# Expert routing in parts beside the attention, second-layer weights per tile, passes of 31 and 15 tiles

## The chip, the core and the metric

The kernel runs on one core of a Trainium2 chip. A core has TensorE (PE, matrix products), VectorE (DVE), ScalarE (ACT), GpSimd (POOL) and SyncE (SP, which here only starts transfers). Matrix products are written to PSUM, everything else is kept in SBUF; large arrays lie in HBM and come by DMA. The engines run their own instruction streams and wait for each other by semaphores. The metric is the device time in microseconds.

## The reference, cut to what matters

x has the shape (4, 1024, 128). The first layer adds a causal attention (16 heads of 64, keys and values from a latent of 32). The second layer is an attention without mask, followed by eight experts of which each row uses two:

```
x = x + layernorm(causal_attention(layernorm(x)))
x = x + layernorm(ffn(layernorm(x)))

def ffn(x):                                   # H = 16 heads of HD = 8, E = 8, K = 2, FF = 512
    q, k, v = x @ Wq + bq, x @ Wk + bk, x @ Wv + bv      # q and k with rotary embedding
    attn = softmax(q @ k.T / sqrt(HD))                   # no mask
    x1 = layernorm(x + (attn @ v) @ Wo + bo) * g1 + be1
    gate_probs = softmax(x1 @ Wg + bg)
    topk_p, topk_i = top_k(gate_probs, K)
    comb = one_hot(topk_i) * topk_p / sum(topk_p)        # summed over K
    h = gelu(x1 @ W1 + b1)                               # for each expert, 128 -> 512, by erf
    y = h @ W2 + b2                                      # for each expert, 512 -> 128
    return layernorm(x1 + sum(comb * y)) * g2 + be2
```

## The kernel before, in words

`build` (L120) runs five stages one after the other, each a block in which every engine has its own instruction list: `prepare_first`, `attend` (the causal attention), `prepare_second`, `attend_full` (the attention without mask) and `experts`. An engine leaves a block only when all engines have ended it.

**`attend_full` (L1023).** A group is one batch and four heads, 16 groups in all; each takes its 1024 queries in two halves and its 1024 keys in eight tiles. That makes 256 steps. In a step TensorE computes the scores of four heads (L1194), two units of products from which only row maxima are taken (L1165), and multiplies the probabilities of the step before with the values (L1207). The maxima run 22 units ahead. VectorE reduces each unit (1024 columns, L1277), ScalarE computes four exponentials (L1257). At step n % 8 == 2 TensorE also transposes the raw output of the last half (`turn_raw`, L1183), and VectorE divides it and puts it into the resident tile `y2`; at n % 8 == 5 it transposes a half's maxima (`turn_max`). Units, `turn_max` and `turn_raw` share two PSUM banks, `ps_m`. Their order is written out ahead of time in a list `queue`; item w uses bank w % 2, and `wait_bank(w)` holds TensorE until item w - 2 has been taken by its reader. GpSimd has nothing to do in this stage beyond its first memsets; SP loads the operands of the group two further on.

**`experts` (L1626).** It has a front (routing), 46 tiles, and a back.

- The front of a batch, in units of half a batch of four tiles of 128 rows: TensorE transposes `y2` (L2308), multiplies with Wo (L2314); VectorE adds the input and measures mean and variance (L1991); ScalarE takes the root (L2232), VectorE scales (L2002), GpSimd applies g1 and be1 (L1915) and had added the bias before (L1898). TensorE transposes again (L2321) and computes the logits (L2329). VectorE's `gate_logits`, `gate_choose` and `gate_slots` (L2007 to L2078) find the two experts, their weights and, with the help of a product that counts earlier rows (`rank`, L2336), the slot of each row in its expert's region. `make_plan` (L2104) works out which expert each tile belongs to. GpSimd's `send` (L1903) writes the rows into `slots` in HBM, 16 indirect DMAs for a batch (L1911).
- The tiles. `HALVES` = 2 passes of `TPH` = 23 tiles of 256 slots, a pass for two batches. The fronts of batches 0 and 1 run in `opening`, before any tile; those of batches 2 and 3 are hung between the tiles of the first pass (`hooks`, L1819). For tile n SP loads the slots seven tiles ahead (`load_tile`, L1832; it waits at L1840 for the scatter of tile n - 8, and the first of a pass for all sends of that pass), TensorE transposes, ScalarE and VectorE split the rows in two parts, VectorE copies the expert's first-layer weights from a resident tile (`stage_w1`, L2141), TensorE computes the hidden layer (L2399), ScalarE the gelu, and TensorE the second layer (`project`, 16 passes, L2409) with second-layer weights that VectorE copied from the resident `w2` (`stage_w2`, L2147). VectorE multiplies with the weight (`take_y`, L2162), and GpSimd scatters the result to `pairs` in HBM (L1938).
- The back of half a batch (a window): SP loads `pairs` and the stage's input (`load_pairs`, L1846), which waits for all scatters of the pass. VectorE sums (`back_sum`, L2166, on top of a base of x1 and the bias product L2361), normalises and adds (`back_norm`, `back_output`), SP stores. The four windows of the first pass are hung between tiles of the second at `BACK_STARTS`; the last four follow the last tile (`closing`).

The rows not written by `send` are written as empty by ScalarE during the causal attention (`blank_slots`, L885): four DMAs from `blank`.

The main loop of TensorE in `experts` shows what a tile is queued behind:

```
            for n in range(N):
                if n + 2 < N:
                    turn(n + 2)
                if n + 1 < N:
                    hidden(n + 1)
                front(hooks(n)[0])
                project(n)
```

## Time and profile before

| what | value |
|---|---|
| median of three runs | 2225.73 us (2223.27 to 2231.54) |
| profiled execution | 2225.14 us |
| its span | 2223.2 us |
| busy PE, PEld | 1779.1 us (80%), 936.1 us (42%) |
| busy DVE, ACT, POOL | 1616.2 us (73%), 1101.5 us (50%), 765.5 us (34%) |

PE is TensorE's products and PEld its weight loads, which run beside them. The shares are means over five stages that have different limits, so they don't say which engine sets the time of any one stage. In the 40 slices of the span, PE stands at 9 tenths from slice 21 to 32 and falls to 5 and 9, 4 and 8 tenths behind it:

```profile
## 2 busy tenths in 40 slices
PE   5748899999989995663899999999999963594880
DVE  2458889889898982574888888888888815373676
POOL 0005768777876885013000000000000005567441
```

### The profile page before, as it was taken

The page shows a single profiled execution, that of the slowest core. Times are in us where ns is not written, and L with a number is a line of the kernel's source. Part 1 is how long each engine was busy: PE and PEld are TensorE (multiplying, and loading weights), DVE is VectorE, ACT ScalarE, POOL GpSimd, SP SyncE. Part 2 cuts the span into 40 slices and gives each one's busy share as a digit, 9 for nine tenths or more (in the row PEclk, how much of TensorE's full clock was granted, in tenths as well). Part 3 has the DMA queues.
Part 4 walks back from the last instruction along what each step waited for, and adds up shares of the span by engine and source line. Part 5 has one row for each costly group of instructions (what it writes and reads, how often), then busy time and mean ns, then how long its engine had stood idle before and what let it go on. Part 6 is the DMA issues. An engine that isn't in the chain of part 4 may idle for free. (4 is left out here: it accounts for less than half of the span.)

```text
span 2223.2 us, 31695 instructions
## 1 busy us (share of the span) xinstructions
PE 1779.1 (80%) x10318; PEld 936.1 (42%) x10318; DVE 1616.2 (73%) x3518; ACT 1101.5 (50%) x2148; POOL 765.5 (34%) x771
## 2 busy tenths in 40 slices
PE   5748899999989995663899999999999963594880
PEld 3324454445545441541333333333333323584770
DVE  2458889889898982574888888888888815373676
ACT  2214444545444452110577777777777751362560
POOL 0005768777876885013000000000000005567441
PEclk8768999999998996875899999999999995697985
DMA  6662452827246202474000011000110010222222
GB/s 198 224 172 63 100 105 49 169 57 137 59 108 112 49 16 71 151 267 166 25 25 25 25 39 34 25 25 25 33 40 25 1 61 30 59 61 63 75 85 77
DMA packets 123103, 174.06 MB, mean 78 GB/s; under 512 B 17736, under 2 KB 87854, under 8 KB 122561
## 3 DMA queue, kind: packets, MB, share of 16 engines
q1 hardware_dynamic: 81536, 144.72, 22.5%
q10 hardware_dynamic: 36416, 18.90, 5.3%
q0 software_dynamic: 4992, 8.48, 1.2%
q8 instruction: 81, 1.33, 0.3%
q14 instruction: 78, 0.63, 0.1%
HBM read 89.58 MB, written 83.72 MB: 78 GB/s over the span
## 5 line engine op out<-in xcount | busy, mean ns | idle before, releaser
L1277 DVE TENSOR_REDUCE f_part_max<-f_ps_m 128x2 f32<-128x1024 f32 x512 | 602.0, 1219 | 149.0 <-PE f_ps_m L1165 146.4
L1257 ACT ACTIVATE f_probs<-f_ps_s 128x512 f32<-128x512 f32 x1024 | 529.1, 604 | 183.4 <-PE f_ps_s L1194 183.4
L905 ACT ACTIVATE a_probs<-a_ps_s 128x512 f32<-128x512 f32 (+1 forms) x608 | 317.2, 575 | 360.2 <-PE a_ps_s L772 186.8
L628 POOL TENSOR_TENSOR a_sums<-a_sums,a_probs 128x512 f32<-128x512 f32 (+3 forms) x384 | 375.1, 1010 | 2.9 <-ACT a_probs L905 2.8
L1194 PE MATMUL f_ps_s<-f_q,f_k 64*128 64x512 f32 x1024 | 353.6, 473 | 10.9 <-ACT f_probs L1257 6.9
L722 PE MATMUL a_ps_w<-a_one,a_many 96*128 96x512 f32 (+3 forms) x768 | 270.9, 412 | 54.9 <-DMA a_one<-k1h 21.7
L1194 PEld LDWEIGHTS f_ps_s<-f_q,f_k 64*128 64x128 f32 x1024 | 142.2, 185 | 338.1 <-ACT f_probs L1257 257.0
L768 PE MATMUL a_ps_s<-a_many,a_one 97*128 97x512 f32 (+1 forms) x608 | 269.7, 465 | 7.7 <-ACT a_probs L905 4.2
L1207 PE MATMUL f_ps_o<-f_probs,f_v 128*32 128x512 f32 x2048 | 273.6, 606 | 0.0
L1894 POOL IOTA e_rows<- 128x32 int32 x2 | 0.3, 186 | 783.8 <-POOLq L1052 783.8
L929 DVE CUSTOM_DVE_ANT_0 a_masked<-a_ps_w,strip_q 128x384 f32<-128x384 f32 (+3 forms) x512 | 224.3, 484 | 38.0 <-PE a_ps_w L722 37.8
L1165 PE MATMUL f_ps_m<-f_k,f_q 63*128 63x512 f32 x1024 | 182.4, 430 | 38.2 <-DMA f_k<-k2h 31.0
L722 PEld LDWEIGHTS a_ps_w<-a_one,a_many 96*128 96x128 f32 x768 | 161.9, 212 | 109.0 <-DVE a_part_max L934 46.8
L934 DVE TENSOR_REDUCE a_part_max<-a_ps_w 128x1 f32<-128x512 f32 x256 | 165.9, 683 | 27.2 <-PE a_ps_w L722 22.1
L768 PEld LDWEIGHTS a_ps_s<-a_many,a_one 97*128 97x128 f32 x608 | 121.9, 203 | 148.1 <-ACT a_probs L905 72.9
L790 PE MATMUL a_ps_o<-a_probs,a_v 128*32 128x512 f32 (+3 forms) x1536 | 170.6, 517 | 0.2 <-ACT a_probs L905 0.2
L628 DVE TENSOR_TENSOR a_sums<-a_sums,a_probs 128x512 f32<-128x512 f32 (+3 forms) x128 | 130.2, 1017 | 13.0 <-ACT a_probs L905 5.2
L1938 POOL DMA_INDIRECT pairs<-e_y_out,e_x_in x92 | 101.7, 1106 | 108.0 <-DVE e_y_out L2162 88.3
L1165 PEld LDWEIGHTS f_ps_m<-f_k,f_q 63*128 63x128 f32 x1024 | 99.5, 191 | 92.0 <-DVE f_part_max L1277 57.0
L628 POOL TENSOR_TENSOR a_sums<-a_probs 128x384 f32<-128x384 f32 (+1 forms) x96 | 109.5, 1153 | 80.8 <-ACT a_probs L905 80.8
L2409 PE MATMUL e_ps_y<-e_w2s,e_hid 128*128 128x128 f32 x736 | 96.4, 288 | 0.0
L2409 PEld LDWEIGHTS e_ps_y<-e_w2s,e_hid 128*128 128x128 f32 x736 | 92.8, 204 | 2.3 <-issue 2.3
(231 smaller groups left out, 2025.4 us busy)
## 6 DMA issues: line engine op xcount, KB each, us to landing
slots<-blank ACTq DMA_DIRECT2D x4, 4615.0 KB, 36.4
a_many<-q1h SPq DMA_DIRECT2D x32, 512.0 KB, 6.8
q1h<-q_hi SPq DMA_DIRECT2D x16, 512.0 KB, 2.7
q1l<-q_lo SPq DMA_DIRECT2D x16, 512.0 KB, 3.8
a_many<-q1l SPq DMA_DIRECT2D x16, 512.0 KB, 8.9
y<-a_y SPq DMA_DIRECT2D x32, 256.0 KB, 2.1
m_y<-y SPq DMA_DIRECT2D x4, 2048.0 KB, 8.0
v<-m_v_ext SPq DMA_DIRECT2D x4, 2048.0 KB, 8.3
```

Of the source, the lines that this page charges most:

```text
L628: eng.tensor_tensor(sums[:, ch, j, lo:HALF], so_far[:, lo:HALF], probs[:, k % NP, j, lo:HALF], ALU.add).then_inc(done, 1)
L722: pe.matmul(ps_w[:, bank, 0:width], q, k, start=True, stop=True).then_inc(work_full, 1)
L768: last = pe.matmul(ps_s[:, m % NS, 0:n], one[buf][0:KROWS, kt * P:(kt + 1) * P], many[buf][0:KROWS, heads, ch * HALF + cols.start:ch * HAL ...
L790: last = pe.matmul(ps_o[R * j:R * j + R, lo:HALF], lhs, probs[:, k % NP, j, lo:HALF], start=kt == 0, stop=k in ENDS)
L905: nc.scalar.activation(probs[:, k % NP, heads, cols], ps_s[:, m % NS, 0:nh * (cols.stop - cols.start)].rearrange("p (j n) -> p j n", j=nh) ...
L929: dve.tensor_tensor_reduce(out=masked[:, bank, 0:width], in0=ps_w[:, bank, 0:width], in1=c["strip_q"][:, HALF - width:HALF], scale=1.0, sc ...
L1165: last = pe.matmul(ps_m[:, w % NW, jj, :], q[buf][own, pair, at], k[buf][own, pair, kk * HALF:(kk + 1) * HALF], start=True, stop=True)
L1194: pe.matmul(ps_s[:, m % NS, :], k[buf][own, j // 2, kt * P:(kt + 1) * P], q[buf][own, j // 2, ch * HALF:(ch + 1) * HALF], start=True, stop ...
L1207: last = pe.matmul(ps_o[R * j:R * j + R, :], v[buf][:, kt, j * R:(j + 1) * R], probs[:, n % NP, j, :], start=kt == 0, stop=kt == NT - 1)
L1257: nc.scalar.activation(probs[:, n % NP, j, :], ps_s[:, m % NS, :], ACT.Exp, scale=scale).then_inc(exp_done, 1)
L1277: dve.reduce_max(part_max[:, h % 2, i, 2 * pair:2 * pair + 2, kk], ps_m[:, place["max", u] % NW, :, :], AX.X).then_inc(max_taken, 1)
L2409: last = pe.matmul(ps_y[:, n % 2, j * D:(j + 1) * D], hid[n % 2][:, f, j * P:(j + 1) * P], w2s[n % 2][:, f * D:(f + 1) * D], start=f == 0, ...
```

## The change

- `PASSES` = (3, 1): the first pass has the rows of batches 0 to 2 in 31 tiles, the second those of batch 3 in 15; the number of tiles stays 46. A region of `slots` has 3072 rows for an expert, and so the empty rows to be written grow from 18.9 to 27.4 MB.
- A class `Routing` holds the tiles of the front for the whole kernel and works on a whole batch at a time. The fronts of batches 0 to 2 are cut into parts that are done at certain steps of `attend_full`, counted from the step in which the batch's last output is transposed. Five of the parts are products, put into `queue` as items of the two banks. GpSimd adds, scales and sends; ScalarE copies, takes the root and the exponentials of the gate.
- Batch 3's front is done between tiles 0 and 14 of the first pass; GpSimd sends it ahead of the scatter of tile 14.
- Second-layer weights and b1 lie together in HBM, and SP loads those of tile n + 2 into one of three buffers at the top of tile n. They are no longer resident and no longer copied by VectorE. Slots are loaded six tiles ahead instead of seven.
- The bias products and bases of the four batches are made between tiles 0 to 20 (`BASE_STARTS`). The six windows of batches 0 to 2 start at tiles 3, 5, 7, 9, 11 and 13 of the second pass, two windows follow the last tile.
- The row of ones of `attend_full` is a short tile that the DMA repeats; two pairs of semaphores in `prepare_first` become one; `strip_q`, `mask_k` and `blank` are freed after the causal attention.

```diff
-HALVES = 2
+PASSES = (3, 1)
+TILES = [2 * n * L // SLOTS + E - 1 for n in PASSES]
...
 def attend_full(nc, t, s, c, routing):
+    BESIDE = B - 1
+    def due(n, table):
+        return [(k, kind, b) for b in range(BESIDE) for k, kind in table
+                if n == (b + 1) * NG * NC * NT + AT_DEN + 1 + k]
+    def routed_on_pe(n):
+        return due(n, ((0, "turn_y"), (2, "out"), (19, "turn_x"), (21, "logits"), (33, "rank")))
...
+        queue += [(kind, b) for k, kind, b in routed_on_pe(n)]
...
+            routing.load_weights(sp)
             for g in range(GROUPS):
+                if g % NG == 2:
+                    routing.load_x(sp, g // NG)
...
+                for _, kind, b in routed_on_pe(n):
+                    route(kind, b)
                 if n > 0:
                     values(n - 1)
...
+                for _, kind, b in due(n, ((0, "copy_y"), (2, "copy_a"), (13, "root"), (19, "copy_x"), (24, "exp"))):
...
+            for b in range(BESIDE):
+                routing.add_bias(pool, b)
+                routing.add_a(pool, b)
+                routing.norm_pool(pool, b)
+                routing.send(pool, b)
...
+                parts = ((7, "measure"), (8, "measure"), (9, "measure"), (10, "measure"), (12, "conclude"), (14, "invert"),
+                         (26, "probs"), (27, "best"), (28, "strike"), (29, "strike"),
+                         (30, "choose"), (31, "weigh"), (36, "find_slots"), (37, "find_weights"),
+                         (38, "plan"))
...
             for n in range(STEPS):
                 for u in (2 * n + LEAD, 2 * n + LEAD + 1):
                     if u < UNITS:
                         take_max(u)
+                    if u % 2 == 0:
+                        take_routed(n)
                 if n % NT == AT_DEN and n >= NT:
                     divide(n // NT - 1)
+                route(n)
...
+class Routing:
+    def out_product(self, pe, b, ps):
+        pe.wait_ge(self.yt_ready, b + 1)
+        for j in range(NT):
+            last = pe.matmul(ps[:, j // 4, j % 4 * D:(j % 4 + 1) * D],
+                             self.turn[:, j // 4, j % 4 * P:(j % 4 + 1) * P], self.wo[:, :], start=True, stop=True)
+        last.then_inc(self.a_made, 1)
...
+    def root(self, act, b):
+        act.wait_ge(self.var_ready, b + 1)
+        self.nc.scalar.activation(self.std[:, :], self.var[:, :], ACT.Sqrt).then_inc(self.std_ready, 1)
...
+    def norm_pool(self, pool, b):
...
+        pool.tensor_tensor(self.x[:, :, :], self.x[:, :, :], self.mv[:, :, 0:1].to_broadcast([P, NT, D]),
+                           ALU.subtract).then_inc(self.pool_steps, 1)
...
+        pool.tensor_copy(self.rows[1][:, tiles, 0:D], self.rows[0][:, tiles, 0:D]).then_inc(self.twin_ready, 1)
...
 def experts(nc, t, s, c, routing):
+            def load_w2(n):
+                h, i = PASS[n], n - START[PASS[n]]
+                if i == 0:
+                    sp.wait_ge(routing.plan_ready, h + 1)
+                wait_from(sp, y_made, n - NW2 + 1)
+                e = sp.value_load(plan[0:1, h, 0, i:i + 1], min_val=0, max_val=E - 1)
+                sp.dma_start(w2s[n % NW2][:, :], t["w2b"][bass.ds(e, 1), :, :].rearrange("n p w -> p (n w)")).then_inc(
+                    w2_in[n % NW2], 16)
...
             for n in range(N):
-                front, back = hooks(n)
...
-                if n + NB - 1 < N:
-                    load_tile(n + NB - 1)
+                if n + 2 < N:
+                    load_w2(n + 2)
+                move_back(backs(n))
+                for m in loads(n):
+                    load_tile(m)
...
             for n in range(N):
-                front(hooks(n)[0])
+                if n == 14:
+                    routing.send(pool, LAST)
                 scatter(n)
```

## Rows read from the trace of the kernel before

**Rows 1.** Table of stretches: start:end length, busy PE, PEld, DVE, ACT, POOL, clock, DMA, GB/s
```profile
1069.50:1821.20 751.70, 714.50 (x4302) 263.63 (x4302) 598.32 (x586) 562.32 (x1087) 0.00 (x0) 1.00 0.09 26
1821.20:1911.00 89.80, 25.12 (x115) 20.67 (x115) 32.89 (x188) 10.44 (x20) 46.38 (x46) 0.52 0.21 68
2028.50:2059.60 31.10, 6.18 (x35) 5.30 (x35) 1.73 (x5) 2.63 (x8) 19.63 (x20) 0.62 0.23 67
2172.80:2223.20 50.40, 0.00 (x0) 0.00 (x0) 35.32 (x141) 1.64 (x8) 3.35 (x4) 0.53 0.26 84
```
**Rows 2.** Order of time, two attention steps: start, duration, engine, line, operation, [idle before]
```profile
1403.39 0.50 PE L1194 MATMUL f_ps_s<-f_q,f_k 64*128 64x512 f32 x2
...
1403.99 2.07 ACT L1257 ACTIVATE f_probs<-f_ps_s 128x512 f32<-128x512 f32 x4 [0.60 <-PE f_ps_s L1194]
...
1404.18 2.36 DVE L1277 TENSOR_REDUCE f_part_max<-f_ps_m 128x2 f32<-128x1024 f32 x2 [0.34 <-PE f_ps_m L1165]
...
1405.55 0.63 PE L1183 MATMUL f_ps_m<-ident,f_raw 128*128 128x128 f32 x4 [0.41 <-DVE f_part_max L1277]
...
1407.10 0.50 PE L1194 MATMUL f_ps_s<-f_q,f_k 64*128 64x512 f32 x2
...
1409.77 0.50 PE L1194 MATMUL f_ps_s<-f_q,f_k 64*128 64x512 f32 x2
```
**Rows 3.** Groups by line and shape behind 1821 us: busy, mean ns, idle before
```profile
L2232 ACT ACT_TABLE_LOAD x14 | 18.0, 1283 | 0.3
...
L2361 PE MATMUL e_ps_b<-e_b,e_comb_t 64*128 64x512 f32 x16 | 9.0, 641 | 0.0
...
L1917 POOL TENSOR_TENSOR e_pre<-e_pre,e_vecs 128x512 f32<-128x512 f32 x8 | 10.3, 1286 | 12.0 <-DVEq L2005 12.0
...
L2236 ACT COPY e_y_t<-e_ps_a 128x512 f32<-128x512 f32 x8 | 4.7, 593 | 21.8 <-PE e_ps_a L2311 21.7
```
**Rows 4.** Order of time, VectorE, one batch's gate from its sum, and the plan
```profile
1867.05 0.22 DVE L2018 TENSOR_REDUCE e_gsum<-e_gexp 128x8 f32<-128x64 f32 x1
...
1874.06 0.22 DVE L2076 TENSOR_REDUCE e_rows<-e_pos 128x8 f32<-128x64 f32 x1
...
1877.51 0.18 DVE L2134 TENSOR_TENSOR e_plan<-e_which,e_route 128x23 int32<-128x23 f32 x1
```
**Rows 5.** Order of time, one tile; then one line: ns min/median/max, first and last start
```profile
2071.18 0.42 DVE L2162 TENSOR_TENSOR e_y_out<-e_ps_y,e_x_in 128x256 f32<-128x256 f32 x1 [0.87 <-PE e_ps_y L2409]
...
2072.64 1.95 PE L2409 MATMUL e_ps_y<-e_w2s,e_hid 128*128 128x128 f32 x16
...
2074.62 0.42 DVE L2162 TENSOR_TENSOR e_y_out<-e_ps_y,e_x_in 128x256 f32<-128x256 f32 x1 [1.46 <-PE e_ps_y L2409]
...
L2162 DVE TENSOR_TENSOR e_y_out<-e_ps_y,e_x_in x46: 414/424/426, 1925.0 to 2172.8; 128x256 f32<-128x256 f32 x46
```
**Rows 6.** Order of time, VectorE, outputs of three tiles beside one window
```profile
2085.76 0.42 DVE L2162 TENSOR_TENSOR e_y_out<-e_ps_y,e_x_in 128x256 f32<-128x256 f32 x1
...
2092.24 0.42 DVE L2162 TENSOR_TENSOR e_y_out<-e_ps_y,e_x_in 128x256 f32<-128x256 f32 x1
...
2096.23 0.42 DVE L2162 TENSOR_TENSOR e_y_out<-e_ps_y,e_x_in 128x256 f32<-128x256 f32 x1
```
**Rows 7.** Waits of SP's DMA queue: line, awaited: us in all, times, longest
```profile
SPq L1840 <- DMA pairs<-e_y_out,e_x_in: 147.0, 29, 22.8
```
**Rows 8.** DMA issues of SP: count, KB each, median us from issue to landing
```profile
e_xn<-xn SPq DMA_DIRECT2D x8, 256.0 KB, 3.0
...
e_xmid<-xmid SPq DMA_DIRECT2D x8, 256.0 KB, 5.5
```
**Rows 9.** Two VectorE lines: ns min/median/max, first and last start, forms
```profile
L934 DVE TENSOR_REDUCE a_part_max<-a_ps_w x256: 673/681/693, 153.5 to 812.2; 128x1 f32<-128x512 f32 x128
...
L2143 DVE CAST e_w1s<-w1p x46: 681/694/2184, 1878.9 to 2165.4; 128x1024 fp32r x46
```
**Rows 10.** Order of time, VectorE, the first sum of the closing windows
```profile
2183.11 0.69 DVE L2170 TENSOR_TENSOR y<-y,e_yk 128x512 f32<-128x512 f32 x1 [9.88 <-DMA e_xmid<-xmid]
```

More of the change, by code:

```diff
@@ L1090, in attend_full @@
         block = ctx.enter_context(nc.Block())
-        taken = {"max": max_taken, "turn": turn_taken, "den": den_taken}
+        taken = {"max": max_taken, "turn": turn_taken, "den": den_taken, "turn_y": routing.yt_ready,
+                 "out": routing.at_ready, "turn_x": routing.xt_ready, "logits": routing.logits_taken,
+                 "rank": routing.rank_taken}
         def unit(u):
@@ L1209, in values, with route @@
                 last.then_inc(pv_done, 1)
+            def route(kind, b):
+                w = place[kind, b]
+                wait_bank(w)
+                into = ps_m[:, w % NW, :, :]
+                if kind == "turn_y":
+                    pe.wait_ge(den_taken, NG * NC * (b + 1))
+                    routing.turn_y(pe, b, into)
+                if kind == "out":
+                    routing.out_product(pe, b, into)
+                if kind == "turn_x":
+                    routing.turn_x(pe, b, into)
+                if kind == "logits":
+                    routing.logits(pe, b, into)
+                if kind == "rank":
+                    routing.rank(pe, b, into)
             for u in range(UPH):
@@ L1266, in _ @@
         def _(pool):
-            pool.memset(ones[:, :, :], 1.0).then_inc(filled, 1)
+            pool.memset(ones[:, :], 1.0).then_inc(filled, 1)
             for i in range(NB):
@@ L1633, in experts @@
+def experts(nc, t, s, c, routing):
     with ExitStack() as ctx:
@@ L2297, in _ @@
                     gelu(n + 1)
-                front(due_front)
-                back(due_back)
+                front(n)
+                base(n)
+                back(backs(n))
             for step in range(CLOSING):
```

1041 lines of the change are left out of this document (563 added, 478 removed).

## The prediction

> **What bounds the kernel now.** I read the table of stretches first, then single steps and tiles in order of time, then the grouped rows, the DMA queue's waits and the landings. The stretch of the unmasked attention, 751.7 us, shows TensorE busy for 714.5 us at the full granted clock (1.00), VectorE for 598 and ScalarE for 562, GpSimd not at all [rows 1]. Behind it lie 89.8 us in which two batches are routed and sent with TensorE busy for 25 of them at clock 0.52, and later 31.1 us in which TensorE does 6 us of work [rows 1]: the 21 tiles in front of that gap are done, the next ones wait until another batch's rows are sent. So two stretches in the expert stage are chains of latency, while the attention is bound by TensorE with a little room beside it.
>
> How little shows in one step. A plain step takes 1409.77 - 1407.10 = 2.67 us; VectorE is busy for 2.36 of it and waits 0.34, ScalarE 2.07 and 0.60. A step with one extra item (four transposes) starts at 1403.39 and ends at 1407.10, 3.71 us: 1.04 more, which is the 0.63 us of the transposes and the 0.41 us for which they wait for a PSUM bank that VectorE still reads [rows 2]. An item put on TensorE there is therefore paid in full. In the expert stage a tile with nothing beside it takes 2074.62 - 2071.18 = 3.44 us, all of it TensorE, and the 16 passes of the second layer are 1.95 us of that [rows 5].
>
> **The profiled execution.** It took 2225.14 us with a span of 2223.2 (1.9 outside it); the median of three runs is 2225.73. I work on the profiled one.
>
> **Part 1: routing of batches 0 to 2 inside the attention.** Per batch, with every item paid as above:
> - TensorE: two sets of eight transposes, 2 x 0.63 + 0.41 = 1.67 each; the out product and the logits, eight matmuls each in two passes, 16 passes as in the second layer, 1.95 + 0.41 = 2.36 each; the rank, 9 or 10 narrow bf16 matmuls, an estimate of 0.8 (between 0.41, the bank wait alone, and 1.67). Sum 8.9, three batches 26.6 us.
> - The two banks. The maxima of the attention use two banks in turn, and an item takes one. After turn_y, out and turn_x it is freed by a ScalarE copy of 1024 columns, at most twice the 0.593 us of one of 512 [rows 3]; that copy ends while TensorE is in its values matmuls, so nothing stands behind it. The logits and the rank are freed by VectorE, but only after it has taken the first maximum of the next step. TensorE's second maximum, and the scores, exponentials and values queued behind it, wait for that: 0.7 us into the step the maximum is due, about 2.1 to 2.3 the bank is free, some 0.2 are won back. The times are estimates by rows 2: a maximum takes half of 2.36. That leaves 1.35 us, twice per batch: 8.1 us.
> - ScalarE: the root loads a table, 1.283 us, and the next exponential loads it back [rows 3], with some 0.2 for the root itself 2.8 us. In that step the take of the raw sums uses up the 0.60 us of room. The fourth scores matmul waits for the first exponential, so TensorE stands too: 8.3 us for three.
> - VectorE: from the sum of the gate to the last weight, 1867.05 to 1874.28, is 7.2 us [rows 4]. Mean, variance and inversion of eight tiles I estimate at 3.2, a little over a third of the 35.32 / 4 = 8.8 us that a closing window of four tiles takes with its sums and scalings [rows 1]. Together 10.4 us a batch, in 14 steps. Each step hides 0.34 us and the slack of a bank about 0.1. Step by step that leaves 0.1 for each of the four measures, 0.8 for the conclusion, 0.35 and 0.6 for probabilities and best, 0.4 for two strikes, 0.15, 0.6 for the choice and the weighing, 0.5 and 0.6 for slots and weights and 0.3 in rounding, together 4.7 (logits and rank lie in the bank wait counted above). Three batches 14.1; the plan, from behind the last weight to 1877.69 [rows 4], is 3.4 us, less its cover 2.8; preparation 0.5 (estimate: six small instructions).
>
> Attention: 26.6 + 8.1 + 8.3 + 14.1 + 2.8 + 0.5 = 60.4 us longer. If only TensorE's own items count it is 26.6; if VectorE's parts (34.8) and ScalarE's nine copies (10.7) are hidden nowhere, 89. I take 60: the room in rows 2 is used step by step, and the step with turn_raw shows no absorption at all.
>
> What is free here: GpSimd does nothing in this stretch [rows 1], so its tensor instructions (at 2 x 1.286 us for 1024 columns, from [rows 3]) have the step's time: four until the second transposes are 10.3 us, due 5 steps (13 us) after the inversion. One batch's 16 sends held a queue for 22.8 us [rows 7]; for batch 2 they begin 23 steps (61 us) before the end. The larger blocks of empty slots are written beside the masked attention, and the semaphores and shorter memset move no engine's queue that ends last: all taken as 0, with a few us either way.
>
> The Trainium skill, page "ScalarE: Activation LUTs", section "What ACT_TABLE_LOAD costs", states the same 1283 ns for the load but adds a drain of some 1380 ns to every switch of tables. By that the three roots would cost about 16.5 instead of 8.3 us and the sum be 8.2 longer. ScalarE's idle time ahead of all 14 loads of this stage is 0.3 us [rows 3]: no drain shows, and the measurement decides.
>
> **Part 2: the expert stage, end of attention (1821.2) to the end of the span, 402.0 us now.**
> - Start. The first output follows the attention after 1925.0 - 1821.2 = 103.8 us [rows 5]. What is left: the first load (2.2 to 3 us) and one tile's chain, estimated at three intervals of a tile (10.3). I take 13.5, bounds 10 and 16.
> - Pass of 31 tiles. 30 intervals x 3.43 = 102.9. TensorE beside it: batch 3 once 6.9 (the items above without bank waits), and eight bias matmul pairs, 16 passes 9.0 us [rows 3], with the turns 9.8. Coupling of engines: now the 20 intervals from 1925.0 to 2028.5 are 103.5, and 68.6 for tiles plus some 18 for two batches leave 16, so 8 for one batch; without the GpSimd tensor instructions that go with a batch now I take 6 (0 to 16).
> - SP in that pass. Its order is second-layer weights for tile n + 2, then rows for tile n + 6, and the rows wait for the scatter of tile n - 2. GpSimd puts the 16 sends of batch 3 ahead of scatter 14, so tile 22's load holds SP as the like one did for 22.8 us [rows 7], and behind it stand the weights of tile 19 (now nothing that is needed soon stands there). From the output of tile 13: sends and the scatter's landing 27 (22.8 and what had passed before SP came to wait, an estimate), two issues and 3.0 of landing, 31.3; gelu 19 is due at about 20.5. Stall 11 us, bounds 0 and 22.8.
> - The weights otherwise. 256 KB land in 3.0 us [rows 8]. The buffer is free when tile n - 1 is projected, and the gelu of n + 2 starts holding TensorE 6.4 us later; issue takes 1.2. So 5.2 us of landing are covered, 0 cost. VectorE loses a copy of 0.42 per tile; TensorE covered it.
> - Pass of 15 tiles. Four intervals without windows, 13.7. Then six windows of back work, one per two tiles, and VectorE bounds: an interval with the normalisation is now 2092.24 - 2085.76 = 6.48, one with the output 3.99 [rows 6]; less 0.5 for the dropped copy and plus 2.9 for the next window's sums, 5.9 and 6.4. Eleven intervals: 7.3 for the first (it waits 2.9 us for its pairs as now), five of each, less 2.2 for the last two without w1 copies, 66.6. Together 80.3 (bounds 65 and 85).
> - End. Now 50.4 us: 10.3 until the first window starts, four windows with 35.3 us of VectorE, a store [rows 1, 10]. Two windows are left: 10 + 18.5 + 2.8 = 31.3.
>
> Sum: 13.5 + 102.9 + 6.9 + 9.8 + 6 + 11 + 80.3 + 31.3 = 261.7, that is 140.3 less.
>
> **Total.** 2225.1 - 140.3 + 60.4 = 2145.2 us.
>
> **Rivals.**
> A. The attention absorbs all but TensorE's items, +26.6: 2111. For it: ScalarE and VectorE are each under 80% busy. Against: rows 2, where an item is paid to the last tenth.
> B. The weights' fetch becomes the bound. 256 KB landed in 5.5 us behind another load [rows 8]; at 7 us each of some 34 tiles paced by TensorE would be 1.8 us late: 61 us, 2206. Against: in this pass only one other load per tile is under way.
> C. GpSimd holds up VectorE: the copy of first-layer weights has a median of 694 ns, but single ones take up to 2184 [rows 9], in a stage where GpSimd's tensor instructions run too. If VectorE's parts meet the 15 long instructions of the three batches (2.6 each), up to 39 us: 2184. Against: the maxima, which read PSUM, kept 673 to 693 ns beside a busy GpSimd [rows 9], and the parts are placed after those instructions. The Trainium skill, page "SBUF — State Buffer", section "Who interferes with whom", states that the port pair that the two engines share is locked for a whole instruction; the longest copy agrees with it.
> D. Slower than before: the two-bank queue loses step. Each batch touches about 23 steps. If an item cost a whole step (2.67) wherever it lands, 69 steps would lose 184 us: 2225 - 140 + 184 = 2269. It decides from 140/69 = 2.0 us per touched step; my sum has 0.9, and turn_raw pays 1.04.
> E. The change doesn't remove the second gap: batch 3 is sent too late for tile 31. That costs up to 31: 2176. Against: its sends end around tile 18.
>
> **Chances.** Forecast, 2118 to 2172: 0.62. A: 0.14. B: 0.06. C: 0.08. D: 0.04. E: 0.06. For 8 in 10 I take 2108 to 2188. About 0.5%, 11 us, is what can be told from no change: all but D, and the far end of B, are faster by more; faster 0.94, same 0.02, slower 0.04.
>
> **What would show it.** Right: the attention stretch at 795 to 830 us; the first output 11 to 16 us behind it; no idle stretch of TensorE before tile 31, but one of about 10 us near tile 19, with SP waiting at the load of tile 22; intervals near 3.5 in the first pass and near 6 behind its end; a close of 31 us. Wrong: an attention that grows by under 35 or over 85 us, gelus waiting for weights tile after tile, or back windows that take 8 us per tile.

## The result, and the profile after

The changed kernel takes 2164.33 us (median of four runs, 2151.45 to 2171.64), the kernel before 2228.11 on the same chip: a ratio of 0.9709, with 0.9653 to 0.9765 as its 95% interval, so 2.9% faster. The profiled execution took 2151.45 us with a span of 2149.3, at the low end of the four; before it was 2225.14 with 2223.2.

The changed kernel's table of stretches (columns as in [rows 1]). The lines are: masked attention, unmasked attention, start of the expert stage, tiles 0 to 18, the interval before tile 19, tiles 19 to 30, the pass of 15 tiles, and the end.

```profile
172.70:870.70 698.00, 631.50 (x3553) 341.60 (x3597) 594.32 (x1513) 334.76 (x639) 531.03 (x554) 0.93 0.46 94
1073.00:1884.00 811.00, 741.34 (x4475) 284.93 (x4474) 626.16 (x816) 582.71 (x1108) 92.09 (x70) 0.97 0.10 31
1884.00:1899.98 15.98, 9.09 (x61) 8.01 (x59) 3.90 (x8) 6.55 (x14) 0.00 (x0) 0.79 0.47 125
1899.98:1976.24 76.26, 75.91 (x609) 69.37 (x607) 47.64 (x156) 40.92 (x97) 40.87 (x40) 1.00 0.40 111
1976.24:2000.62 24.38, 8.72 (x35) 6.84 (x33) 1.54 (x3) 3.50 (x9) 14.63 (x15) 0.58 0.34 97
2000.62:2038.39 37.77, 37.77 (x333) 37.77 (x331) 16.55 (x34) 21.34 (x55) 22.54 (x22) 1.00 0.52 142
2038.39:2118.39 80.00, 57.62 (x434) 54.16 (x432) 65.11 (x229) 52.43 (x98) 32.95 (x31) 0.92 0.51 149
2118.39:2149.30 30.91, 0.00 (x0) 0.00 (x0) 24.04 (x95) 1.23 (x6) 1.94 (x2) 0.50 0.26 77
```

Against [rows 1]: the unmasked attention is 811.0 us instead of 751.7, and its clock 0.97 instead of 1.00. The 89.8 us of routing and the gap of 31.1 us in front of the second pass are gone. In their place stand 16.0 us of start and one interval of 24.4 us with TensorE busy for 8.7. The end is 30.9 instead of 50.4. From the end of the attention to the end of the span it is 265.3 us instead of 402.0. So 59 us were paid in the attention for 137 in the expert stage. Ahead of both 3.5 us more are lost: the masked attention is 9.8 us longer, but it begins 4.3 us earlier and the part between the two attentions is 2.0 us shorter.

**The unmasked attention, step by step.** The table gives how much longer a step is than the same step of the kernel before, from the first scores product of each of the 256 steps in the two traces. Steps are counted from the one behind the step in which the batch's last output is transposed; steps left out differ by less than 0.12 us, but for four with 0.28 to 0.38 of either sign.

| step | what | predicted, each batch | batch 0 | batch 1 | batch 2 |
|---|---|---|---|---|---|
| 0, 19 | transposes of y2 and x1 | 3.34 | 2.81 | 2.81 | 2.83 |
| 2, 21 | out product, logits | 4.72 | 4.77 | 4.77 | 4.77 |
| 33 | rank | 0.8 | 0.72 | 0.72 | 0.74 |
| 22, 23 | logits taken behind a maximum | 1.35 | 1.14 | 1.16 | 3.25 |
| 34 | rank taken behind a maximum | 1.35 | 0.77 | 0.76 | 0.94 |
| 14 to 16 | root and two table loads | 2.8 | 4.93 | 4.92 | 6.21 |
| 10, 29 to 31, 39, 40 | VectorE's parts; in batch 2 with the plan | 4.7; with the plan 7.5 | 1.91 | 2.17 | 6.93 |

The root in the changed kernel's order of time (start, duration, engine, line, operation, idle time before):

```profile
1315.38 0.59 ACT L1286 COPY f_raw<-f_ps_o 128x512 f32<-128x512 f32 x1
1315.99 1.28 ACT L1883 ACT_TABLE_LOAD   x1
1317.28 0.21 ACT L1883 ACTIVATE r_std<-r_var 128x8 f32<-128x8 f32 x1
1317.51 1.28 ACT L1301 ACT_TABLE_LOAD   x1
...
1318.80 2.06 ACT L1301 ACTIVATE f_probs<-f_ps_s 128x512 f32<-128x512 f32 x4
1319.45 0.50 PE L1220 MATMUL f_ps_s<-f_q,f_k 64*128 64x512 f32 x1 [2.60 <-ACT f_probs L1301]
...
1324.37 1.94 PE L1233 MATMUL f_ps_o<-f_probs,f_v 128*32 128x512 f32 x8
...
1328.26 1.06 PE L1233 MATMUL f_ps_o<-f_probs,f_v 128*32 128x512 f32 x8
```

Between the end of the copy (1315.97) and the next exponentials (1318.80) lie 2.83 us: two loads of 1.28 and the root, without a pause. TensorE waits 2.60 of them. What follows was not foreseen: eight values products that take 1.06 us take 1.94 at 1324.37. The stretches around the root (columns as before) show why:

```profile
1301.70:1315.20 13.50, 12.84 (x80) 4.44 (x77) 12.19 (x25) 10.44 (x21) 0.00 (x0) 1.00 0.01 2
1315.20:1321.10 5.90, 3.16 (x22) 1.16 (x20) 3.30 (x4) 5.46 (x9) 2.45 (x2) 1.00 0.00 0
1321.10:1327.90 6.80, 6.50 (x28) 3.26 (x26) 3.30 (x5) 2.94 (x6) 6.58 (x4) 0.50 0.01 2
1327.90:1340.00 12.10, 11.34 (x74) 4.59 (x74) 9.22 (x9) 9.19 (x17) 0.52 (x1) 1.00 0.04 11
```

TensorE was busy for 3.2 of 5.9 us, and then the granted clock was 0.50, the lower of its two levels, for 6.8 us. In the trace's record of the clock a fall comes five times between the first batch's end and the end of the attention, 34 us in all: at the three roots and, in batch 2, at the logits and the plan. The drain that the Trainium skill, page "ScalarE: Activation LUTs", section "What ACT_TABLE_LOAD costs", adds to each load does not show here either: the loads stand end to end with the work on both sides.

**The interval before tile 19.** SP's waits (line, awaited: us in all, times, longest), then the order of time:

```profile
SPq L2257 <- DMA pairs<-e_y_out,e_x_in: 46.0, 23, 19.7
```

```profile
1966.05 0.34 SPq L2269 DMA_DIRECT2D e_w2s<-in_w2b  x1
1986.88 0.37 SPq L2259 DMA_DIRECT2D e_x_in<-slots  x1
1988.03 0.34 SPq L2269 DMA_DIRECT2D e_w2s<-in_w2b  x1
...
1991.10 1.57 ACT L2516 ACTIVATE e_hid<-e_ps_h,e_w2s 128x256 f32<-128x256 f32 x4 [17.65 <-DMA e_w2s<-in_w2b]
...
1996.92 3.67 PE L2596 MATMUL e_ps_y<-e_w2s,e_hid 128*128 128x128 f32 x16
```

SP stands at the slots of tile 22 until 1986.88, and issues the weights of tile 19 only behind them; the gelu of tile 19 waits 17.65 us for them. The 16 passes of the projection, 1.95 us in [rows 5], then take 3.67: here too TensorE comes back at the lower clock.

### The profile page after: what moved, and what is told of

Same layout as the page of the kernel before. It is cut to its first block and busy times, and to the rows that moved or that the text cites. A ratio compares the mean times of both kernels' runs of the same rounds, so it can differ in the third digit from the quotient of the medians.

```text
span 2149.3 us, 31713 instructions
## 1 busy us (share of the span) xinstructions
PE 1779.2 (83%) x10272; PEld 931.1 (43%) x10318; DVE 1575.9 (73%) x3431; ACT 1100.7 (51%) x2130; POOL 773.0 (36%) x769
## 5 line engine op out<-in xcount | busy, mean ns | idle before, releaser
L1220 PE MATMUL f_ps_s<-f_q,f_k 64*128 64x512 f32 x1024 | 345.2, 479 | 18.3 <-ACT f_probs L1301 14.7
L1233 PE MATMUL f_ps_o<-f_probs,f_v 128*32 128x512 f32 x2048 | 278.9, 617 | 0.0
L1191 PE MATMUL f_ps_m<-f_k,f_q 63*128 63x512 f32 x1024 | 191.8, 440 | 52.4 <-DMA f_k<-k2h 29.3
L2315 POOL DMA_INDIRECT pairs<-e_y_out,e_x_in x92 | 96.4, 1047 | 168.8 <-DVE e_y_out L2418 153.2
L1940 POOL DMA_INDIRECT slots<-r_rows,r_slot x64 | 63.4, 990 | 236.4 <-DVEq L2101 217.8
L636 POOL TENSOR_TENSOR a_sums<-a_probs 128x384 f32<-128x384 f32 (+1 forms) x96 | 109.5, 1155 | 80.3 <-ACT a_probs L915 80.3
## 6 DMA issues: line engine op xcount, KB each, us to landing
slots<-blank ACTq DMA_DIRECT2D x4, 6695.0 KB, 45.6
```

Source lines behind the costliest of these rows:

```text
L636: eng.tensor_tensor(sums[:, ch, j, lo:HALF], so_far[:, lo:HALF], probs[:, k % NP, j, lo:HALF], ALU.add).then_inc(done, 1)
L1191: last = pe.matmul(ps_m[:, w % NW, jj, :], q[buf][own, pair, at], k[buf][own, pair, kk * HALF:(kk + 1) * HALF], start=True, stop=True)
L1220: pe.matmul(ps_s[:, m % NS, :], k[buf][own, j // 2, kt * P:(kt + 1) * P], q[buf][own, j // 2, ch * HALF:(ch + 1) * HALF], start=True, stop ...
L1233: last = pe.matmul(ps_o[R * j:R * j + R, :], v[buf][:, kt, j * R:(j + 1) * R], probs[:, n % NP, j, :], start=kt == 0, stop=kt == NT - 1)
```

## The experiments

Runs of one series were made on the same chip: the first is `e0_again`, `e1_nb16`, `e2_newton`, `e4_p22`; the second `e5_first` to `e8_best`; the third `e9_pieces` to `e12_best_root`. Whole times are compared inside a series alone. No run undoes the routing beside the attention alone or the weights per tile alone; what each is worth is read from the stretches above.

**The wait at tile 19.** `e1_nb16`:

```diff
...
-        NB = 8
+        NB = 16
...
```

> 16 instead of 8 buffers for slots and outputs of tiles: SP's load of tile n + 6 then waits for the scatter of tile n - 10 instead of n - 2. Theory H (SP is held by the scatter of tile 14 behind the 16 sends, and the weights of tile 19 stand behind it in SP's queue): the longest wait of SP at a slot load falls from 19.7 us to under 1, the interval of 24.4 us at tile 19 becomes 3.5 to 4, the drop of the granted clock from 1990 to 2011 goes with it, and the kernel is 19 to 22 us faster than the changed one. Rival L (the weights land late by themselves, or GpSimd's lag of some 20 us holds VectorE's outputs): the interval stays above 15 us and the gain is under 6.

Measured: 2129.88 us against 2150.21 of the changed kernel in that series, 20.3 less. The wait of SP for scatters is gone (SP's waits in `e1_nb16`, the three rows that are left for scattered rows, none of them at the load of a tile):

```profile
SPq L73 <- DMA pairs<-e_y_out,e_x_in: 7.0, 1, 7.0
SPq L2277 <- DMA pairs<-e_y_out,e_x_in: 0.4, 1, 0.4
SPq L2275 <- DMA pairs<-e_y_out,e_x_in: 0.2, 1, 0.2
```

Outputs 18 and 19 in its order of time:

```profile
1987.66 0.42 DVE L2418 TENSOR_TENSOR e_y_out<-e_ps_y,e_x_in 128x256 f32<-128x256 f32 x1 [1.05 <-PE e_ps_y L2596]
1992.34 0.42 DVE L2418 TENSOR_TENSOR e_y_out<-e_ps_y,e_x_in 128x256 f32<-128x256 f32 x1 [2.90 <-PE e_ps_y L2596]
```

4.68 us instead of 24.38 (3.5 to 4 were expected), at a granted clock of 1.00, so the stall was 19.7 us and the pass of 31 tiles without it is 118.7 instead of 138.4. Theory H stands; GpSimd's 16 sends and the late scatters are still there, so Rival L falls. The edit also doubles the buffers of the outputs, so the run alone would not tell SP's wait from one of VectorE. The order of time above does: the gelu waited for the weights, and no output waited for a buffer there.

**The root.** `e2_newton` (batch 3 keeps its root):

```diff
-                    if kind == "root":
-                        routing.root(act, b)
...
+    def refine(self, pool, b):                  # GpSimd, three times, from a first value by VectorE
+        pool.tensor_tensor(self.std[:, :], y, y, ALU.mult)
+        pool.tensor_tensor(self.std[:, :], self.std[:, :], self.var[:, :], ALU.mult)
+        pool.tensor_scalar(self.std[:, :], self.std[:, :], -0.5, 1.5, ALU.mult, ALU.add)
+        pool.tensor_tensor(out, y, self.std[:, :], ALU.mult)
```

> In the unmasked attention the root of the variances of batches 0 to 2 is worked out without ScalarE: VectorE makes a first value from the bits (two instructions), idle GpSimd three Newton steps (12 small instructions). No table load is left in the attention. Theory R (the two table loads cost 2.9 us at the step behind the root, and the granted clock, which falls for 6.8 to 10.2 us just behind, another 2.0 to 3.3): the steps 14 to 16 behind each batch's end lose 4.9, 4.9 and 6.2 us less, no clock segment of 0.50 is left behind the roots, attention 795 instead of 811, the whole 15 to 17 us faster than the changed kernel. Rival T (the table loads alone; the clock falls for another reason, the mean of a step with little TensorE work): 8 to 9 us faster, the clock still falls. Rival D (the two extra VectorE instructions and the settles cost as much as they save): under 4 us.

Measured: steps 14 to 16 lose nothing any more, and the batches cost 12.1, 14.2 and 21.1 us instead of 17.5, 18.8 and 24.1 in `e0_again`. The attention is 13.4 us shorter, less than Theory R's 15 to 17 and more than Rival T's 8 to 9. The clock still falls four times in it, at the logits of batches 1 and 2 and at the steps 31 and 39 of batch 2; in `e0_again`, which has the root, it falls seven times, at the logits of these batches and at steps 31, 34 and 39 too. The stretches before and behind the fall at the logits of batch 1 in `e2_newton`:

```profile
1535.50:1542.30 6.80, 6.45 (x46) 3.27 (x42) 4.71 (x4) 4.10 (x8) 0.00 (x0) 1.00 0.32 92
1542.30:1549.10 6.80, 5.35 (x24) 1.93 (x22) 3.02 (x5) 2.76 (x5) 0.00 (x0) 0.50 0.25 78
```

TensorE was busy for 6.45 of 6.80 us, the logits' products among them, and the clock fell all the same. So a pause of TensorE, as at the root, is not what every fall has in front of it. The median is 2146.30 against 2150.21, 4 us less with a spread of 11 in either kernel: in whole times the gain can't be told. The last two kernels below repeat it.

**VectorE's parts.** `e6_slack`:

```diff
...
-                parts = ((7, "measure"), (8, "measure"), (9, "measure"), (10, "measure"), (12, "conclude"), (14, "invert"),
+                parts = ((8, "measure"), (12, "conclude"), (14, "invert"),
...
-                        routing.spread_of(dve, b, range(2 * (k - 7), 2 * (k - 6)))
+                        routing.spread_of(dve, b, range(NT))
...
```

> All eight measures of mean and variance of a batch in one step (8 behind the batch's end), 2.24 us of VectorE, instead of two in each of four steps. Theory S (VectorE can lag by about 1.2 us, one maximum, before TensorE waits for a bank, and makes up 0.3 a step; so the conclusion, 1.2 us in one step, cost nothing): the step and the next ones lose 0.5 to 1.1 us for each batch where the four steps lost 0.2 together; the attention is 1 to 3 us longer than 809. The prediction's rule (0.44 us of a part hidden, the rest paid) gives 1.8 us for each batch and 5 in all. Rival N (VectorE's lag is hidden in any size): no change.

Measured (a single execution): step 10 of the count above loses 0.97, 0.95 and 0.96 us instead of 0.21, and no other step changes by more than the clock's falls do; the attention is some 3 us longer than in `e0_again`. Eight measures at once cost 0.76 us more for each batch, not 1.8. They take VectorE 1.63 us and not 2.24, so part of that difference is their size. In the order of time of `e6_slack`, batch 0, steps 9 and 10:

```profile
1330.18 0.50 PE L1220 MATMUL f_ps_s<-f_q,f_k 64*128 64x512 f32 x2
...
1330.57 1.63 DVE L1967 BATCH_NORM_STATS2 r_st<-r_x 128x6 f32<-128x128 f32 x8
...
1332.12 2.33 DVE L1339 TENSOR_REDUCE f_part_max<-f_ps_m 128x2 f32<-128x1024 f32 x2
...
1332.84 0.50 PE L1220 MATMUL f_ps_s<-f_q,f_k 64*128 64x512 f32 x2
...
1334.51 0.50 PE L1191 MATMUL f_ps_m<-f_k,f_q 63*128 63x512 f32 x2 [0.62 <-DVE f_part_max L1339]
...
1335.95 0.60 PE L1200 MATMUL f_ps_m<-ident,f_neg_max 128*4 128x128 f32 x4 [0.71 <-DVE f_part_max L1339]
```

The first maximum of step 9 begins 1.94 us into its step instead of 0.78, and the step still lasts 1332.84 - 1330.18 = 2.66 us, the plain 2.67. The price comes one step later, in the step that also has `turn_max` (L1200): there TensorE's second maximum, and with it all that is queued behind it, waits until 1334.51. Theory S stands, with one addition: a lag that a plain step hides is paid where the next item of the two banks, `turn_max` or `turn_raw`, stands. The changed kernel shows the same: its steps 10, 31 and 39, which have one of these, hold 1.61 of the 1.91 us of the last row of the table in batch 0, while in steps 29 and 30 a lag of 0.83 us costs 0.15 each. The conclusion, which the prediction priced at 0.8, costs nothing: in `e2_newton`, where no root follows it, no step from 11 to 18 is longer than before.

**The place of the takers.** `e5_first`:

```diff
-                    if u < UNITS:
-                        take_max(u)
                     if u % 2 == 0:
                         take_routed(n)
+                    if u < UNITS:
+                        take_max(u)
```

> VectorE takes the logits and the rank of a batch before the first maximum of the next step instead of behind it. Theory K (TensorE's second maximum, and what is queued behind it, waits for the bank that the taker frees, 1.14 us behind the logits and 0.77 behind the rank, more where the granted clock falls with it): the steps behind the logits and the rank lose under 0.5 us each, and the attention is 3 to 5 us shorter than 809. Rival M (VectorE's own work is the price and not its place: the two small chains of 0.7 us then delay the first maximum as much): within 1 us of 809.

Measured (a single execution): the 0.77 us behind the rank is gone in all three batches, the 1.14 behind the logits in one; in the two others the clock falls at that place and leaves 1.16 and 1.10. The attention is about 7 us shorter than in `e0_again`, some of it by where the clock fell. Theory K stands; in `e12_best_root`, which has the same order of takers, steps 22 and 23 lose nothing in any batch, and step 34 under 0.1 us. In the changed kernel the wait reads so:

```profile
1387.30 0.21 DVE L2073 TENSOR_TENSOR r_pos<-f_ps_m,r_route 128x64 f32<-128x64 f32 x1
1387.62 0.50 PE L1191 MATMUL f_ps_m<-f_k,f_q 63*128 63x512 f32 x2 [1.51 <-DVEq L2076]
```

**The division into passes.** `e4_p22`:

```diff
-PASSES = (3, 1)
+PASSES = (2, 2)
...
-        BACK_STARTS = {START[1] + a: v for v, a in enumerate((3, 5, 7, 9, 11, 13))}
+        BACK_STARTS = {START[1] + a: v for v, a in enumerate((3, 7, 11, 15))}
```

> The division into passes alone undone: 23 and 23 tiles (batches 0, 1 and 2, 3), four windows beside the second pass and four behind it; routing of batches 0 to 2 beside the attention stays, as do the weights per tile. Theory P: the end has four windows again, 49 us instead of 31 (18 more); the second pass has two windows fewer beside tiles and so 2 x (12.5 - 6.9) = 11 us less; the plan of the first pass moves to batch 1 and one plan is the same in cost; 18.9 instead of 27.4 MB of empty slots. Together 5 to 9 us slower than the changed kernel, the stall at tile 19 unchanged. Rival G: the second gap comes back (the first slots of tile 23 wait for batch 3's sends): 25 us or more slower.

Measured: 2158.94 against 2150.21, 8.7 us slower; the last output lies 50.5 us before the span's end instead of 31, and the interval before tile 19 is 24.7 us. Theory P stands, Rival G falls: about 9 us of the gain belong to the division. That is what is left after the larger blocks of empty rows that it brings; in `e4_p22` these are 4.6 MB again, and TensorE's waits for the negated maxima 3.5 us instead of 7.0 in `e0_again`.

**What moves the whole time.** `e0_again` and, in the third series, `e10_control` are the changed kernel itself.

> The changed kernel once more, for a second trace, because its executions differ by more (2151 to 2172 us) than those of the kernel before (2223 to 2232). Theory V1: the spread lies ahead of the unmasked attention, in the masked attention, whose operand loads share the DMA engines with 27.4 MB of empty slots; then the start of the unmasked attention (1073.2 us) moves by as much as the whole time, while the attention stays at 811 us (step 2.67, 17.0 us more for each of the first two batches, 25.7 for the third) and the expert stage at 265. Theory V2: the spread lies in the fetches of second-layer weights; then the start stays within 3 us and the 31-tile pass (138 us) moves. Whole time 2150 to 2172 under both.

Measured: 2150.21 us (2145.94 to 2156.46). Attention (0.6 us more) and tiles (138.3 for the pass) are as in the first trace; the masked attention, counted here and for `e5_first` to `e8_best` from the first to the last of ScalarE's exponentials, is 692 us instead of 697. The two traced executions took nearly the same whole time, 2151.73 and 2151.45, so this run does not decide. The trace of `e10_control` below does: its span is 28.5 us longer than the first one's, its unmasked attention begins at 1098.5 us instead of 1072.6, and its pass of 31 tiles takes 138.4 again. Theory V1 has the right place for the difference between these two; the spread among executions on one chip was not traced.

`e7_blank`:

```diff
...
+                if part < 2:
+                    of = t["slots"][0].rearrange("(q n p) w -> q p n w", q=2, p=P)[part]
+                    count = BLOCKS * SLOTS // P // 2
+                else:
+                    e, count = part - 2, PASSES[1] * L // P if part < 2 + E else (E - 1) * SLOTS // P
+                    of = t["slots"][1][e * REGION:e * REGION + count * P, :].rearrange("(n p) w -> p n w", p=P)
...
```

> The empty rows of the second pass are written only where tiles of one batch can read them (8 x 1024 and 1792 rows instead of 26368), in nine small DMAs of their own, one in each of the groups 7 to 15 of the masked attention; 18.9 MB instead of 27.4. Theory B (the greater amount written delays the operand loads of the masked attention; its traces are 692 to 701 us long in the changed kernel and 687.7 before): masked attention 687 to 692 us, the median 3 to 8 us below that of the changed kernel. Rival J (the groups of the masked attention vary by themselves, whatever is written): no difference beyond the spread, the same 692 to 701.

Measured: 2170.12 us, with a masked attention of 709 us. In numbers both theories missed, and the changed kernel itself was not run in this series: on this chip `e5_first` and `e6_slack`, which leave the masked attention alone, took 732 and 725 us for it. But the groups tell more than the sum. In `e5_first` the groups with a transfer of empty rows take 50.8, 50.7, 52.0 and 50.8 us, the first two 41 and 46, the others 43 to 47; in `e7_blank` only the two with a 6.7 MB transfer do (51.1 and 51.5), and those with 0.5 MB take 42 to 44. From issue to landing the large ones took 59 us there, longer than a group. That gave Theory W.

`e10_control`: no edit.

> The changed kernel again, on the chip of the next three, so that they can be compared. By Theory W (a transfer of 6.7 MB of empty slots outlasts a group of the masked attention of 44 us, at 45 to 60 us from issue to landing, and the 16 KB of negated maxima of the next group's heads come late behind it; the 4.6 MB transfers of before took 36) the four groups with a transfer are the long ones, TensorE's wait for these maxima sums to between 5 and 33 us, and the whole time goes with it: 2146 to 2190.

`e9_pieces`:

```diff
...
+BLANKS = [(h, (ALL * i // 8 * P, ALL * (i + 1) // 8 * P)) for h in range(HALVES) for i in range(8)]
...
-                if causal and s % 3 == 2 and s // 3 < 2 * HALVES:
-                    blank_slots(s // 3)
+                for part in range(len(BLANKS)) if causal else ():
+                    if min(part, GROUPS - 1) == s:
+                        blank_slots(part)
```

> The same 27.4 MB of empty slots in 16 transfers of 1.7 MB, one in each group of the masked attention, instead of four of 6.7 MB. Theory W (one transfer that outlasts its group): each lands in 10 to 16 us, TensorE's wait for the maxima is under 1 us, the masked attention takes 686 to 690 us, the median is 4 us or more below the control (as much as the control's waits), and the executions lie closer together. Rival A (the amount counts, however it is cut): masked attention as in the control.

Measured: 2174.47 us for the control and 2154.53 for the pieces, 20 less for the same bytes. Landings of the empty slots, waits of TensorE for the negated maxima, and the masked attention (columns as before) in the kernel before,

```profile
slots<-blank ACTq DMA_DIRECT2D x4, 4615.0 KB, 36.4
```

```profile
PE a_ps_s L768 <- DMA a_many<-a_rows: 3.4, 1, 3.4
```

```profile
177.00:865.20 688.20, 626.43 (x3599) 337.47 (x3597) 593.49 (x1513) 334.31 (x639) 531.38 (x554) 0.94 0.40 83
```

in the changed kernel (its masked attention stands above),

```profile
slots<-blank ACTq DMA_DIRECT2D x4, 6695.0 KB, 45.6
```

```profile
PE a_ps_s L778 <- DMA a_many<-a_rows: 10.0, 4, 5.5
```

in `e10_control`,

```profile
PE a_ps_s L778 <- DMA a_many<-a_rows: 21.0, 5, 7.0
```

```profile
175.70:896.20 720.50, 645.78 (x3598) 348.98 (x3597) 593.53 (x1513) 336.98 (x639) 529.84 (x553) 0.90 0.46 91
```

and in `e9_pieces`:

```profile
PE a_ps_s L780 <- DMA a_many<-a_rows: 3.4, 1, 3.4
```

```profile
183.90:874.60 690.70, 631.86 (x3598) 338.91 (x3597) 595.93 (x1513) 334.37 (x639) 529.03 (x553) 0.93 0.40 92
```

A group lasts some 44 us. A 36 us transfer ends inside it; one of 45 us or more reaches into the loads for the next group, TensorE waits, and the clock of the stretch goes from 0.94 to 0.90. Cut into pieces of 1.7 MB the stretch is 690.7 us, 2.5 more than before. Theory W stands and the Rival A of that expectation falls. Three things that Theory W said did not come: the pieces land in 18 us, not 10 to 16; the executions are as far apart as ever (2143 to 2159); and TensorE's wait is 3.4 us, not under 1. That wait is the one at the stage's first product, which the kernel before has too. Why the same transfer takes 45 us in one series and 59 in another was not settled, nor what moves the time of the pieces.

**Together.** `e8_best` is `e1_nb16`, `e2_newton` and `e7_blank` with the first pass's plan in four parts. `e11_best` has 17 small transfers of empty rows instead, and the takers first. `e12_best_root` is `e11_best` with the root on ScalarE.

```diff
-                         (38, "plan"))
+                         (38, "plan"), (40, "plan"), (41, "plan"), (42, "plan"))
```

> Together: 16 buffers for slots and outputs, the root by GpSimd's Newton steps, the smaller empty rows, and the plan of the first pass in four parts, at 38, 40, 41 and 42 steps behind the batch's end. If the parts add: 20 for the buffers, 13 for the root, 3 to 4 for the plan (5.4 us now in one step, with a part in each of four steps 1 to 2) and 0 to 8 for the rows: 2107 to 2116 us. Rival: what one part gives comes back elsewhere (the batch's clock falls, the masked attention): above 2122.

Measured: 2135.85, far above what was expected: the two large transfers cost the masked attention as in `e7_blank` (716 us), and the clock fell six times in the attention, which was 801 us. The rival's range came true. The plan's step loses 2.03 us instead of 5.43, but the later parts of the plan cost too: steps 39 to 43 lose 4.9 us together instead of 5.6 in the changed kernel, so the division saved 0.7 and not 3 to 4.

> Together: 16 buffers for slots and outputs, the root by GpSimd's Newton steps, logits and rank taken ahead of the first maximum, the first pass's plan in four parts, and the empty slots in 17 small transfers (18.9 MB, those of the second pass only where they can be read). If the parts add, against the changed kernel's 2149.6 us span with 5 us of waits: 20 for the buffers, 8 to 13 for the root, 3 for the plan, 2 to 4 for the takers, 5 for the transfers: 2103 to 2113 us. Rival: the granted clock falls elsewhere in the attention and takes back half of the root's gain: 2112 to 2120.

Measured: 2119.48 us (2114.63 to 2126.99), 0.9514 of the kernel before (0.9492 to 0.9536) and 55.0 us less than the control of the series. The rival's range came true, not the sum of the parts.

> The same with the root left on ScalarE, so that the pair tells what the root costs when the masked attention is quiet. Theory R (two table loads, 2.9 us, and the fall of the granted clock behind them, 1.5 to 3): 8 to 14 us slower than the kernel with Newton steps. Rival Q (the clock falls once per batch in any case, at the root or at the logits, so only the table loads count): 6 to 9 us slower, and both traces show about as many clock falls in the attention.

Measured: 2126.70, 7.2 us more than `e11_best`. The attention of `e11_best`, then of `e12_best_root`:

```profile
1079.00:1871.20 792.20, 740.92 (x4474) 284.47 (x4470) 625.89 (x819) 573.25 (x1098) 99.26 (x106) 0.98 0.11 32
```

```profile
1071.40:1870.20 798.80, 738.84 (x4474) 283.10 (x4470) 625.57 (x816) 581.79 (x1107) 92.11 (x70) 0.98 0.11 32
```

They are 6.6 us apart at the same mean clock. By steps, the root (14 to 16) costs 15.0 us in `e12_best_root` and 0.3 in `e11_best`, but the logits and the steps 31 and 32 (21, 22, 31, 32) cost 9.3 us in `e12_best_root` and 17.2 in `e11_best`: in the one the clock falls at the root of all three batches, in the other at the logits and at step 31 of two. So in this pair more than half of what the root cost came back elsewhere, and 2 to 3 us for each batch were left. That is Rival Q's mechanism, and the 7.2 us of the medians lie in its range and below Theory R's. It is not settled by this: the executions of the two kernels overlap (2114.63 to 2126.99 and 2118.46 to 2130.00). The number of falls tells little, six in `e11_best` and four in `e12_best_root`, where traces of the changed kernel itself have five, six and seven.

## Why the prediction was right, and where it was not

The forecast was 2145 us, the measured median 2164.3, the profiled execution 2151.5; range and direction held. The likeliest case came, but several of its terms were off and some of the errors cancelled.

- **Attention: 60.4 forecast, 60.0 by the steps.** That the two agree is luck: the root was 7.8 us more, VectorE's parts 6.4 less, TensorE's items 1.7 less. TensorE's items were sized well: 24.9 for 26.6. The two banks cost 8.0 for 8.1, of which some 2 are a fall of the clock in batch 2. Two terms failed. The root cost 16.1 instead of 8.3: the loads cost 2.8 a time as worked out, and the rest is the granted clock, 0.50 for some time behind each root, which the sum did not hold. Where the clock falls differs between traces: in `e0_again` the root cost 11.7 and steps 22 and 23 7.9 instead of 5.6, with the attention as long. VectorE's parts with plan and preparation cost 11.0 instead of 17.4. The failing step is "Each step hides 0.34 us and the slack of a bank about 0.1": a plain step hides nearly all of a lag of VectorE of about one maximum (1.16 us in `e6_slack`), and most of what is paid is the lag that is left at a step with `turn_max` or `turn_raw`. So most parts cost nothing. The plan alone was larger than forecast, 4.9 for 2.8: its 3.4 us end in a step with `turn_raw`, which waits 4.02 us for VectorE, and some 1.3 us are the clock, which fell behind that wait.
- **Start: 13.5 forecast, 16.0 measured**, part of it at the lower clock (0.79).
- **Pass of 31 tiles.** Without the stall 125.6 forecast and 118.7 measured: beside the 102.9 for the tiles 15.8 instead of 22.7, about what the products alone were taken for (6.9 and 9.0), so nothing shows for coupling and turns. Tiles 0 to 18 take 4.2 us on average, tiles 19 to 30 3.43. The stall was forecast at the right tile by the right queue, at 11 us inside bounds of 0 to 22.8; it was 19.7. From output 13 to the gelu of tile 19 there were 34.0 us for 31.3 forecast, and that gelu was due after 16.3, not 20.5, since the tiles ran faster. The other 2 us are the clock behind the wait. The two errors, 6.9 too much and 8.7 too little, nearly cancel, which is luck again.
- **Pass of 15 tiles and end: 80.3 and 31.3 forecast, 80.0 and 30.9 measured.** Intervals beside windows alternate between 5.9 and 6.6 to 7.0 us, the second a little above the 6.4 taken, with VectorE busy for 65 of 80 us; the first one is 5.4 us instead of 7.3.
- **Taken as 0: the larger blocks of empty rows.** This is the step that was wrong in kind. The masked attention grew by 9.8 us in the profiled execution and by 32 in the control. In the profiled execution most of that was made up by the earlier start and the shorter part behind it, which nobody forecast, so 3.5 us were left. With them the errors of the sum come to some 6 us, the distance from 2145 to 2151.5. The median lies 19 us above the forecast; the other executions have no trace, so that a longer masked attention makes them slower is likely from `e10_control`, but not shown. The prediction named the masked attention as the cover and did not set the length of one transfer against the group that it lies beside.

The rivals. A (26.6 for the attention) fell with the table of steps. D is the attention's cost in steps: 0.87 us for each of 69 touched ones, not 2.0. E did not come: tile 31 follows without a gap. For B and C three rows of the changed kernel, the landing of the weights, and VectorE's reductions and copies of first-layer weights (ns min/median/max):

```profile
e_w2s<-in_w2b SPq DMA_DIRECT2D x46, 258.0 KB, 2.7
```

```profile
L1339 DVE TENSOR_REDUCE f_part_max<-f_ps_m x512: 1205/1216/1226, 1047.1 to 1850.6; 128x2 f32<-128x1024 f32 x171
```

```profile
L2405 DVE CAST e_w1s<-w1p x46: 682/694/823, 1886.2 to 2102.3; 128x1024 fp32r x46
```

The weights land in 2.7 us and tiles run at 3.43 where nothing else is due, so B fell. C did not come because its condition did not: in the attention none of VectorE's routing instructions runs beside one of GpSimd's tensor instructions, and in the expert stage GpSimd has none left. The copies of first-layer weights, of which six took 1.58 to 2.18 us in the kernel before, each beside a GpSimd tensor instruction, now take 823 ns at most. The maxima were never at risk: none of 512 is longer than 1226 ns, 24 of them beside a GpSimd tensor instruction. By that the trace agrees with the Trainium skill, page "SBUF — State Buffer", section "Who interferes with whom": a VectorE instruction with at most one SBUF input, outside the two-port modes, does not contend with GpSimd.

## What to carry to other kernels

Work moved beside a stage that TensorE bounds is paid at TensorE's price, item by item, and saves what its latency cost elsewhere; here that was 59 us for 137. Before a transfer is called free because it is off the path, hold its time from issue to landing against the stretch whose loads follow it, and cut it until it fits. A wait in a queue is worth what stands behind it: one slot load held the weights of the next tiles, and eight more buffers removed 20 us.

## What was not expected of the hardware

The granted clock falls from 1.00 to 0.50 inside a stage that TensorE bounds and stays there for a while: 6.8 us behind a root step in which TensorE was busy for 3.2 of 5.9 us, 34 us of the unmasked attention in all, and at the lower level the same eight products take 1.94 us instead of 1.06. Not every fall has a pause in front of it: in `e2_newton` it came at the logits with TensorE busy for 6.45 of the 6.80 us before. What sets it off there stays open. Taking away the root's pause saved 6 to 13 us of the attention, less than its steps had cost in `e12_best_root`, since falls at the logits and behind them were left or came instead. A transfer of 6.7 MB took 45.6 us from issue to landing (median of four) in one trace and 59 in another, beside the same work.
